# Experts' part of an attention and mixture-of-experts block: a ring of four transpose banks, later weight splits, residuals by two tiles

**Profiler page.** How to read it: one execution, slowest core, us unless ns; L and a number is a source line. 1 busy time by engine, 2 the same in 40 slices (tenths; PEclk the granted TensorE clock), 3 DMA queues, 4 the chain that set the end, 5 groups by cost and what they waited for, 6 DMA issues and landing times. The chain is left out here.

```text
span 2487.8 us, 42484 instructions
## 1 busy us (share of the span) xinstructions
PE 2318.9 (93%) x14504; PEld 2081.0 (84%) x14504; DVE 2033.7 (82%) x4014; ACT 1660.3 (67%) x4293; POOL 924.0 (37%) x827
## 2 busy tenths in 40 slices
PE   4999999989999999989999999899999999758976
PEld 3898999878999999878999999789999999657754
DVE  5888888888888888988888898888888888654445
ACT  3777777766677777767777777667777777543333
POOL 1333333343333333443333333333333333033443
PEclk8999999999999999999999999999999999958988
DMA  3222222222222222212222222223222221444766
GB/s 116 60 73 67 66 65 62 67 64 65 84 69 56 56 56 56 80 47 85 68 56 56 56 56 56 62 60 86 55 55 55 56 56 38 184 169 155 243 195 211
DMA packets 119916, 206.70 MB, mean 83 GB/s; under 512 B 16596, under 2 KB 63064, under 8 KB 117656
## 3 DMA queue, kind: packets, MB, share of 16 engines
q1 hardware_dynamic: 113448, 181.16, 25.5%
q0 software_dynamic: 5680, 18.62, 2.6%
q10 hardware_dynamic: 576, 4.19, 0.4%
HBM read 121.86 MB, written 31.20 MB: 62 GB/s over the span
## 5 line engine op out<-in xcount | busy, mean ns | idle before, releaser
L782 ACT ACTIVATE eT_hi<-turn_bank 128x512 fp32r<-128x512 f32 (+1 forms) x1024 | 493.1, 516 | 489.2 <-PE turn_bank L544 482.1
L1148 DVE TENSOR_REDUCE mx<-score_bank 128x1 f32<-128x402 f32 (+1 forms) x1024 | 562.2, 567 | 110.4 <-PE score_bank L529 104.4
L1003 DVE TENSOR_TENSOR eT_lo<-turn_bank,eT_hi 128x512 fp32r<-128x512 f32 (+1 forms) x1024 | 570.8, 583 | 59.9 <-ACT eT_hi L782 49.3
L885 ACT ACTIVATE e<-score_bank,nmax 128x402 f32<-128x402 f32 (+1 forms) x1024 | 593.7, 596 | 8.4 <-DVE nmax L1153 3.5
L544 PE MATMUL turn_bank<-ident,e 128*128 128x128 f32 (+1 forms) x3328 | 486.2, 274 | 23.1 <-DVE eT_lo L1003 16.7
L544 PEld LDWEIGHTS turn_bank<-ident,e 128*128 128x128 f32 (+1 forms) x3328 | 401.6, 141 | 57.5 <-issue 16.9
L369 POOL TENSOR_TENSOR straight<-straight,turned_q 128x512 f32<-128x512 f32 x189 | 241.9, 1294 | 488.6 <-DVE turned_q L1013 476.2
L528 PE MATMUL score_bank<-kr,qc_hi 128*128 128x402 f32 (+1 forms) x1024 | 388.7, 380 | 11.1 <-ACT e L885 5.7
L529 PE MATMUL score_bank<-kr,qc_lo 128*128 128x402 f32 (+1 forms) x1024 | 355.2, 347 | 0.0
L347 POOL TENSOR_TENSOR qr_lo<-straight,qr_hi 128x512 fp32r<-128x512 f32 x191 | 246.4, 1305 | 8.8 <-ACT qr_hi L782 8.8
L347 POOL TENSOR_TENSOR wr_lo<-wr_in,wr_hi 128x384 fp32r<-128x384 f32 x64 | 64.7, 1011 | 477.6 <-ACT wr_hi L782 477.6
(11 more groups left out here) (221 smaller groups left out, 4214.8 us busy)
## 6 DMA issues: line engine op xcount, KB each, us to landing
kr<-new_keys_hi SPq DMA_DIRECT2D x186, 100.5 KB, 2.2
kr<-new_keys_lo SPq DMA_DIRECT2D x186, 100.5 KB, 2.2
wr_in<-in_w_first SPq DMA_DIRECT2D x64, 288.0 KB, 2.8
wq_in<-in_w_first SPq DMA_DIRECT2D x64, 256.0 KB, 2.6
wo_in<-wo_scratch SPq DMA_DIRECT2D x48, 256.0 KB, 2.6
h_scratch<-h SPq DMA_DIRECT2D x39, 256.0 KB, 3.1
early_ew<-in_expert_w SPq DMA_DIRECT2D x8, 1024.0 KB, 12.1
kr<-new_keys_hi SPq DMA_DIRECT2D x62, 99.0 KB, 2.2
```

Source lines behind the costliest of these rows:

```text
L782: return nc.scalar.activation(out, in_, ACT.Copy)
L885: nc.scalar.activation(e32[:, lo:lo + width], score_bank[:, c, 0:width], ACT.Exp, bias=nmax[:, at.p, t:t + 1], accum_out=sums[:, at.p, t, ...
L1003: return nc.vector.tensor_tensor(out, full, f32(high), ALU.subtract)
L1148: nc.vector.tensor_reduce(mx[:, c:c + 1], score_bank[:, c, 0:CHUNKS[c][2]], AX.X, ALU.max).then_inc(max_part, 1)
```

**Old kernel.**

| what | value |
|---|---|
| time, median of 3 runs | 2486.92 us (2484.32 to 2487.6) |
| the profiled execution, its own time | 2489.5 us |
| its span | 2487.8 us |
| mean granted TensorE clock | 0.962 |
| busy: PE, DVE, ACT, POOL | 93%, 82%, 67%, 37% of the span |
| routing stage, first to last transpose | 2169.3 to 2218.5 us |
| expert tiles, first row gather landed to last product's sum | 2252.0 to 2387.6 us |
| output stage | 2392.7 to 2487.8 us |
| DMA share of the output stage (2388 us on) | 20.46 MB, 205 GB/s mean |
| chain that ended last, its largest single piece | stores of the output, 2% of the span |

**Computes.**

```python
x = x + cross_attention(layernorm(x), ctx, ...)      # x: 4 x 512 x 512; 16 heads, 1601 keys of 128
z = layernorm(x)
logits = z @ router_w + router_b                     # 8 experts
top2, idx = top_k(logits, 2);  w = softmax(top2)
h = silu(z @ expert_w[e] + expert_b[e])              # 512 x 512 each; only the two chosen count
y = z + (sum_k w_k * h_k) @ proj_w + proj_b
x = x + norm_w * y / sqrt(mean(y * y) + 1e-6)
```

**Change tried.** The transposes of the routing stage go through the four hidden banks and four pairs of split buffers. The weights of experts 0 to 3 are split during routing in the order of their numbers; those of 4 to 7 during the first expert tiles (4 and 5 low on VectorE, 6 and 7 on GpSimd), and each of the first eight tiles waits for its own expert's split alone. For that, each expert gets at least one tile. Four buffers hold the hidden rows in place of three (the list h; its indices still go by three). Residuals are loaded, and results stored, in pairs of tiles through three pair buffers; two of the three lie over the expert weights' high parts and are loaded after the last expert product. In the output stage three tiles are scaled ahead in place of two, and VectorE combines ahead of the mean square. The projection's weights are split at tiles 9 and 11 in place of 2 and 4.

```diff
...
-SPLIT = (3, 0, 4, 1, 5, 2, 6, 7)
+AHEAD = 4
...
-        for e in SPLIT[:4]:
+        for e in range(AHEAD):
...
-    h = [sb(f"h{i}", [P, D]) for i in range(3)]
-    x_res = [sb("x_res0", [P, D])]
+    h = [sb(f"h{i}", [P, D]) for i in range(4)]
...
+        later = [[over(shared, f"later{k}_{i}", [P, 2, D]) for i in (1, 2)] for k in (0, 1)]
...
-    z_plus = [sb(f"z_plus{i}", [P, D]) for i in range(3)]
-    x_res += [sb(f"x_res{i}", [P, D]) for i in (1, 2)]
+    with ExitStack() as shared:
+        zT_more = [tuple(over(shared, f"zT{p}_{half}", [P, KD, P], F32R) for half in ("hi", "lo")) for p in (2, 3)]
+    z_plus = [sb("z_plus", [P, 2, D])] + later[0]
+    x_res = [sb("x_res", [P, 2, D])] + later[1]
+    zTs = zT + zT_more
+    plus_of = lambda n: z_plus[n // 2 % 3][:, n % 2, :]
+    res_of = lambda n: x_res[n // 2 % 3][:, n % 2, :]
...
+    wide_bank = lambda n: hid_bank[n % 4][:].rearrange("p (k c) -> p k c", k=KD)
...
-    OWN = (0, 1, 2)
+    OWN = (4, 5)
+    SHARED = (0, 1, 2, 3, 6, 7)
...
             for g in (2, 3):
...
-            for e in SPLIT[4:]:
+            for e in range(AHEAD, E):
...
             for e in range(E):
...
-            def load_residual(n):
-                if n >= 3:
-                    sp.wait_ge(s["y_ready"], n - 2)
-                sp.dma_start(z_plus[n % 3][:], plus_dram[:, n, :]).then_inc(s[f"res_in{n % 3}"], 16)
-                if n >= 3:
-                    sp.wait_ge(s[f"out_stored{n % 3}"], 16 * (n // 3))
-                sp.dma_start(x_res[n % 3][:], x1_dram[:, n, :]).then_inc(s[f"res_in{n % 3}"], 16)
+            def load_residual(k):
+                if k >= 3:
+                    sp.wait_ge(s["y_ready"], 2 * k - 4)
+                    sp.wait_ge(s[f"out_stored{k % 3}"], 16 * (k // 3))
+                two = slice(2 * k, 2 * k + 2)
+                sp.dma_start(z_plus[k % 3][:], plus_dram[:, two, :]).then_inc(s[f"res_in{k % 3}"], 16)
+                sp.dma_start(x_res[k % 3][:], x1_dram[:, two, :]).then_inc(s[f"res_in{k % 3}"], 16)
...
             def fetch_normed(n):
                 if n >= 2:
...
-                sp.dma_start(z_plus[n % 2][:], z_rows[:, n, :]).then_inc(s[f"z_back{n % 2}"], 16)
+                sp.dma_start(z_plus[0][:, n % 2, :], z_rows[:, n, :]).then_inc(s[f"z_back{n % 2}"], 16)
...
             def store_plus(n):
...
-                sp.dma_start(plus_dram[:, n, :], z_plus[n % 2][:]).then_inc(s[f"plus_stored{n % 2}"], 16)
+                sp.dma_start(plus_dram[:, n, :], z_plus[0][:, n % 2, :]).then_inc(s[f"plus_stored{n % 2}"], 16)
...
                 if t == TILES - 4:
                     for i in (0, 1):
...
-                    for n in range(3):
-                        load_residual(n)
-            for n in range(NT):
-                name, count = added(n)
-                sp.wait_ge(s[name], count)
-                sp.dma_start(out_rows[:, n, :], x_res[n % 3][:]).then_inc(s[f"out_stored{n % 3}"], 16)
-                if n + 3 < NT:
-                    load_residual(n + 3)
+                    load_residual(0)
+            sp.wait_ge(s["hid_ready"], TILES)
+            for k in (1, 2):
+                load_residual(k)
+            for k in range(NT // 2):
+                for n in (2 * k, 2 * k + 1):
+                    name, count = added(n)
+                    sp.wait_ge(s[name], count)
+                sp.dma_start(out_rows[:, 2 * k:2 * k + 2, :], x_res[k % 3][:]).then_inc(s[f"out_stored{k % 3}"], 16)
+                if k + 3 < NT // 2:
+                    load_residual(k + 3)
             for i in range(3):
-                sp.wait_ge(s[f"out_stored{i}"], 16 * len(range(i, NT, 3)))
+                sp.wait_ge(s[f"out_stored{i}"], 16 * len(range(i, NT // 2, 3)))
...
         @block.gpsimd
...
             def plus(n):
...
-                nc.gpsimd.tensor_tensor(z_plus[n % 2][:], z_plus[n % 2][:], pb[:], ALU.add).then_inc(s["plus_ready"], 1)
+                nc.gpsimd.tensor_tensor(z_plus[0][:, n % 2, :], z_plus[0][:, n % 2, :], pb[:], ALU.add).then_inc(s["plus_ready"], 1)
...
             def weights_low(e):
-                pool.wait_ge(s["w_hi"], SPLIT.index(e) + 1)
+                pool.wait_ge(s["w_hi"], e + 1)
...
-            for e in SPLIT:
-                if e not in OWN:
-                    weights_low(e)
+            for e in SHARED[:AHEAD]:
+                weights_low(e)
...
             def gather(t):
...
             for t in range(TILES):
...
+                if t in (5, 7):
+                    weights_low(SHARED[AHEAD + (t - 5) // 2])
...
             def residual(n):
...
-                pool.wait_ge(s[f"res_in{n % 3}"], 32 * (n // 3 + 1))
-                nc.gpsimd.tensor_tensor(x_res[n % 3][:], y[n % 2][:], x_res[n % 3][:], ALU.add).then_inc(s["pool_out"], 1)
+                pool.wait_ge(s[f"res_in{n // 2 % 3}"], 32 * (n // 6 + 1))
+                nc.gpsimd.tensor_tensor(res_of(n), y[n % 2][:], res_of(n), ALU.add).then_inc(s["pool_out"], 1)
...
             def turn_z(n):
...
-                if n >= 2:
-                    pe.wait_ge(s["z_lo"], n - 1)
-                turn(z_bank[n % 2], tile_at(n), s["z_turned"])
+                if n >= 4:
+                    pe.wait_ge(s["z_lo"], n - 3)
+                turn(wide_bank(n), tile_at(n), s["z_turned"])
...
             def route(n):
...
-                hi, lo = zT[n % 2]
+                hi, lo = zTs[n % 4]
                 for k in range(KD):
...
-            turn_z(0)
+            for n in range(3):
+                turn_z(n)
             for n in range(NT):
-                if n + 1 < NT:
-                    turn_z(n + 1)
+                if n + 3 < NT:
+                    turn_z(n + 3)
...
             def hidden(t):
...
+                if t < E:
+                    if t in OWN:
+                        pe.wait_ge(s["w_lo_dve"], OWN.index(t) + 1)
+                    else:
+                        pe.wait_ge(s["w_lo_pool"], SHARED.index(t) + 1)
                 if t >= 4:
...
-            pe.wait_ge(s["w_lo_dve"], len(OWN))
-            pe.wait_ge(s["w_lo_pool"], E - len(OWN))
...
             for t in range(TILES):
...
             def z_high(n):
...
-                if n >= 2:
-                    act.wait_ge(s["routed"], n - 1)
-                hi(zT[n % 2][0][:], z_bank[n % 2][:]).then_inc(s["z_hi"], 1)
+                if n >= 4:
+                    act.wait_ge(s["routed"], n - 3)
+                hi(zTs[n % 4][0][:], wide_bank(n)).then_inc(s["z_hi"], 1)
...
             def weights_high(e):
...
+            weights_high(0)
...
                     if g < 3:
...
-                    if i == 1:
-                        weights_high(SPLIT[2 * g])
+                    if i == 3 and g < 3:
+                        weights_high(g + 1)
                 if g < 2:
...
-                weights_high(SPLIT[2 * g + 1])
...
                 if t >= 1:
...
-                if t == 2:
+                if t < E - AHEAD:
+                    weights_high(AHEAD + t)
+                if t == 9:
...
-            scale_rows(0)
-            scale_rows(1)
+            for n in range(3):
+                scale_rows(n)
...
             for n in range(NT + 1):
...
                 if n >= 1:
...
-                if n + 2 < NT:
-                    scale_rows(n + 2)
+                if n + 3 < NT:
+                    scale_rows(n + 3)
...
             def z_low(n):
...
-                low(zT[n % 2][1][:], z_bank[n % 2][:], zT[n % 2][0][:]).then_inc(s["z_lo"], 1)
+                low(zTs[n % 4][1][:], wide_bank(n), zTs[n % 4][0][:]).then_inc(s["z_lo"], 1)
...
             def weights_low(e):
-                dve.wait_ge(s["w_hi"], SPLIT.index(e) + 1)
+                dve.wait_ge(s["w_hi"], e + 1)
...
                 if g < 2:
...
-                if g < 3:
-                    weights_low(OWN[g])
...
             def choose(k, left, top):
...
+            step(nc.vector.tensor_scalar(tiles_of[:], tiles_of[:], 1.0, None, ALU.max))
...
                 if t >= 1:
...
-                if t == 4:
+                if t in (1, 2):
+                    weights_low(OWN[t - 1])
+                if t == 11:
...
             def add_residual(n):
...
-                dve.wait_ge(s[f"res_in{n % 3}"], 32 * (n // 3 + 1))
+                dve.wait_ge(s[f"res_in{n // 2 % 3}"], 32 * (n // 6 + 1))
                 if n >= 2:
...
-                nc.vector.tensor_tensor(y[n % 2][:], hid_bank[n % 2][:], z_plus[n % 3][:], ALU.add).then_inc(s["y_ready"], 1)
+                nc.vector.tensor_tensor(y[n % 2][:], hid_bank[n % 2][:], plus_of(n), ALU.add).then_inc(s["y_ready"], 1)
...
                 if n % 3 == 2:
...
-                    dve.wait_ge(s[f"res_in{n % 3}"], 32 * (n // 3 + 1))
-                    nc.vector.tensor_tensor(x_res[n % 3][:], y[n % 2][:], x_res[n % 3][:], ALU.add).then_inc(s["dve_out"], 1)
+                    nc.vector.tensor_tensor(res_of(n), y[n % 2][:], res_of(n), ALU.add).then_inc(s["dve_out"], 1)
...
                 if n + 1 < NT:
...
```

(4 more changed lines are left out.)

**Predicted.** Attention binds the first 2,160 us and is unchanged; only the last 325 us can move. Sum: 2486.9 - 10 (routing) + 5.2 (expert tiles) - 13 (output) = 2469 us, range 2455 to 2483.

**After the run.** Run time stayed within half a per cent, down by 0.27%.

| what | before | after |
|---|---|---|
| time, median of 18 runs each | 2486.56 us (2480.07 to 2492.45) | 2479.69 us (2474.68 to 2484.91) |
| ratio of the times | | 0.9973, 95% interval 0.9964 to 0.9981 |
| the profiled execution: its own time, span | 2489.5, 2487.8 us | 2475.3, 2473.6 us |
| mean granted TensorE clock | 0.962 | 0.969 |

The change is 0.27% faster, 6.7 us by the ratio, where 18 us were forecast. The two profiled spans differ by 14.2 us, but 5.6 us of that is the attention part, whose code is the same: its last store was issued at 2163.3 us before and at 2157.7 us after. Each figure comes from one profiled execution. One execution of a later kernel (the square root ahead of the scaling) took 4569.02 us and is left out of its ratio as a slow run; all others were fast.

The account below looks back on a forecast made before the run.

Parts of the forecast that it names:

- the output stage: Projection and output, about 100 us: pairs end each residual load's wait for a store; bytes allow some 68 us; 13 us off.
- Routing, forecast -10 us: Routing, 16 tiles, about 52 us: four banks, fewer splits on ScalarE, tiles every 2.47 us, 39.5 in all; 10 us off.
- come 2 us late: Start of routing: the first tile starts about 2 us later, behind the split of expert 0.
- Expert tiles, forecast +5.2 us: 39 expert tiles: GpSimd's low parts of experts 6 and 7 delay gathers of tiles 6 and 8, 5 us; VectorE step 0.2.
- The extra VectorE step for one tile per expert: At least one tile per expert adds one small VectorE step, 0.2 us; the count of tiles stays 39.
- The way to the other side: Strongest case against the gain: held gathers and late residual loads give 2494 us; slower was given 0.05.
- Late gathers in the tile stage (over 10 us): Part of the case for 2494 us: GpSimd's splits hold the gathers for over 10 us.
- late first rows: Output stage, case for 2494 us: 2 MB of late residual loads delay first rows by as much as the pairs give.

**Why the forecast of an 18 us gain was wrong.**

**The main cause.** The measured gain, 6.7 us in place of 18, is what the ring of four transpose banks in routing gives. With that ring alone on the kernel before, the time fell to 0.9962 of it (0.9947 to 0.9977); with the whole change it fell to 0.9973 (0.9964 to 0.9981). All else in the change comes to about nothing, because its two other gains were cancelled by its own side effects. Residuals and stores by pairs shortened the output stage to 86.1 us when the order of that stage was put back, but with the order of the change it took 93.5 us, against 95.1 us before. The splits' leaving routing let the last transpose start 7.0 us ahead of the ring alone when GpSimd's subtractions were held back, but in the change these subtractions held up three small VectorE steps and cost 8.0 us. The tile stage took 3.5 us more on top.

**Where the forecast failed: the output stage.** It was to lose 13 us, because a load of residuals no longer waits for a store to land. That wait did go (11.8 us of VectorE's waiting before, none in the changed kernel's list of waits), but the stage took 93.5 us in place of 95.1: this term alone was off by 11.4 us. The step that failed is that the removed wait was counted as gained, with no other wait in its place; it put the new order of the stage at nothing, without a reason: rows are now scaled three tiles ahead, and the square root stays behind the scaling in ScalarE's order. The rows of the tile asked for are not there yet: GpSimd issues their gathers in order with the residual additions, seven of the last ten tiles' right behind one, and they took 3.4 to 9.1 us to land. So ScalarE stood for the rows of a later tile with the root of an earlier one not computed, and VectorE waited 18.0 us for roots, against 1.6 us before. With the root moved ahead of the scaling, and nothing else, the stage took 88.0 us and that wait 4.7 us. With the old order and the pairs it took 86.1 us; with the new order on the kernel before, 93.5 us and no gain in time (1.0002). So the pairs are worth 7 to 9 us of the stage with the old order and nothing that stands out of its scatter of about 2 us with the new one. The 13 us were too many even so, by 4 to 6 us, and more than the 11.8 us that VectorE had waited. In the time of the whole program the pairs' gain is not shown: with the old order and the pairs it was 0.9963 of that before (0.9950 to 0.9975), no lower than the 0.9962 of the ring alone. That a late root also delays GpSimd's next gather is what the timeline shows; no run took the residual additions off GpSimd, so how much of the wait is this feedback and how much is plain gather time (9.1 us for the slowest) stays open.

**Routing, forecast -10 us, measured -9.8 us to the last transpose.** The size came out by luck: the ring and the splits' removal were to bring tiles at TensorE's own 2.47 us. The ring alone gave 10.8 us, and the removal's further 7.0 us were taken back by a collision that the forecast did not have. The first transpose was to come 2 us late, behind ScalarE's split of expert 0, and came 3.1 us late for another reason: GpSimd's subtraction, 4.5 us, then ran while VectorE came to z_var, its addition on four numbers a partition on the way to the first transpose, and this step of 0.17 us ended only with it, after 3.23 us, and twice more after 3.56 and 3.58 us. In the kernel before the two never met. With GpSimd's subtractions held back until VectorE was past that step, and expert 0 still split first, the first transpose was not late at all (6.1 us after the attention's last store, against 6.0 before the change), and the last one started 8.0 us earlier than in the change. Nor is 2.47 us TensorE's pace throughout: while the granted clock was 1.00, tiles came 1.3 us apart, in the change and in that kernel. The Trainium skill, page SBUF — State Buffer, section Who interferes with whom, states that a VectorE instruction in a two-port mode, which a tensor_scalar can enter, is blocked by a GpSimd instruction that was issued first, for the whole of that instruction. The trace agrees: 3.23 to 3.58 us against 0.17 us without the overlap.

**Expert tiles, forecast +5.2 us, measured +3.5 us.** The mechanism was as forecast: the gathers stand behind GpSimd's two subtractions. With those on VectorE TensorE's wait for gathers fell from 8.8 to 5.1 us and the stage to 134.9 us (the whole time, 0.9969 of that before, does not differ from the change's clear of noise). Only one of the two subtractions held a gather that TensorE stood for. The extra VectorE step for one tile per expert lies in the stretch that grew by 0.8 us; it grew by as much with the ring alone, which lacks that step, so no cost of it is seen.

**The way to the other side.** Late gathers in the tile stage (over 10 us) and late first rows, which were to cost as much as the pairs give, were to make 2494 us. With 10 us off for routing these terms give 2487 us at 10 us for the gathers; 2494 asks for 17 us there. The late gathers did cost, 3.5 us. As to the first rows, they could be scaled 6.8 us after the first gather was issued and not 4.9 us, 1.9 us lost. The real threat, the order of ScalarE's instructions in the output stage, was not named.

**What to carry to other kernels.**

An engine that works in order should do what others wait for before it asks for something that may be late: scaling rows one tile further ahead looked like more slack and turned every late gather into a wait of the whole chain. Before counting a gain from a removed wait, look for the next wait in the same loop that the diff makes longer, and price each moved line, not only each moved byte. A tiny instruction on the chain can take as long as a big one of another engine that it must not overlap; look at its longest duration, not its mean. And a change that measures as one of its parts may hold other parts that cancel: only the parts by themselves show it.

**What the runs showed of the hardware.**

A VectorE tensor_scalar of 128x4 took 0.17 us alone, and 3.23 to 3.58 us when GpSimd's 128x2048 subtraction (4.5 us) had started before it; it ended with that subtraction (the first time both at 2165.1 us). The bn_stats and bn_aggr steps that ran beside the same subtraction kept their length: 0.67 us for the last of the former, as before.

Routing kept TensorE busy for 20 us on end in the kernel with the held-back subtractions (10.00 of 10.00 us in two windows), and the granted clock stayed at 0.50, the 1.2 GHz level; in the tile stage it rose to 1.00 between 5.1 and 7.6 us after the first tile's transpose, in all eight profiles. TensorE's stop of 3.7 to 3.9 us early in the tile stage was followed by 3.4 us at 0.50 in each of the four kernels that have it, and so was a stop of 2.2 us in the kernel with pairs and the old order; in the kernel without GpSimd's late subtractions, where no stop was over 1.0 us, the clock stayed at 1.00 for the rest of the stage.
